# Normalising attention heads on the chip: transposes in place of a round trip through DRAM

## The chip, the core and the metric

The kernel runs on one core of one Trainium2 chip. The metric is the device time of one execution in microseconds (us). The engines of the core are named as the profile names them: PE is TensorE (PEld its weight loads), DVE VectorE, ACT ScalarE, POOL GpSimd and SP SyncE, which only issues transfers. TensorE writes its results to PSUM, eight banks of 128 x 512 floats, and the other memories are SBUF on the core and DRAM beside it.

## The reference

Sixteen sequences of 512 tokens with 256 features pass through a feed-forward block (two shared experts and two of sixteen routed experts), attention with sixteen heads of width 16, and the feed-forward block again. The part that the change touches is the end of attention:

```python
scores = einsum('bhqd,bhkd->bhqk', q, k) / sqrt(16) + bias   # bias: ALiBi, 8 heads look back, 8 ahead
attn = softmax(scores, axis=-1)
out = einsum('bhqk,bhkd->bhqd', attn, v)                     # B=16, H=16, S=512, hd=16
out = out.transpose(0, 2, 1, 3).reshape(B, S, D)
x = x + out @ Wf + bf
```

The kernel divides by the softmax's sum after the product with v. A column of ones beside each head's v gives the sum as a seventeenth row next to the sixteen rows of the head.

## The kernel before, in words

A planner in `schedule` lists the pieces of work with an engine, a cost, a due time, what they need and which buffers they take. `Plan.run` plays these lists through once with those costs and writes an order for each engine. Each engine then executes its order strictly in sequence and waits on semaphores, so a piece that waits holds up all that stands behind it on its engine. PSUM banks are handed out by the planner too: a use has a largest number of banks at a time (`BANKS`: 4 for "fill", 4 for "row", 4 for "score", 1 for "out").

Layer 0's feed-forward of the first six sequences comes first, up to about 400 us. Then follows attention, one sequence b after another, four groups g of four heads each. A group goes through "rows" (scores for the row maximum, PE line 1192, maximum on DVE lines 1623 and 1629), "shift" (the maximum is turned and written into `q_stack` by two small transfers of ACT, line 1412), "scores" (PE 1229, exponential on ACT 1385), "mask" (POOL 1834) and "values" (PE 1249). Between these pieces the planner places all other work: the feed-forward of layer 0 for later sequences and of layer 1 for earlier ones, their routing, their scatters and fetches by POOL, and the tiles of 256 rows of the routed experts ("tile transpose" PE 1124, "tile hidden" PE 1137, "tile out" PE 1149), whose rows and weights come by transfers of SP.

The four heads of a group end in one "out" bank, 32 rows apart: 16 rows of the head, one row of the sum, 15 rows of no use. From there:

- "o put": ACT copies the bank to `o_raw` (line 1393) and issues a transfer of 256 KB to `o_store` in DRAM (1396). There is one `o_raw`, so the next copy waits until this transfer has landed.
- "heads", for each half m of the heads (two groups): ACT waits for both transfers and issues two more (1422, 1425). One gathers the 8 x 16 rows of the heads into `o_pack`, the other spreads each of the 8 rows of sums over 16 rows into `den`. DVE takes the reciprocal of `den` in four pieces of 128 columns (1728), and POOL multiplies (1840).
- "project": PE multiplies both halves of `o_pack` with `w_o` (line 1262, sixteen matmuls), and DVE adds the result to x (1734). Then layer 1's feed-forward of that sequence begins.

After the last sequence the last part of layer 1 stands alone: routing of sequence 15, a table of expert rows, its scatters, zero fills, 33 tiles, fetches and the output.

Of the kernel before, what the change touches and what calls it, by code (L numbers as in the profile page):

```python
# [5 lines left out]
F32 = mybir.dt.float32  # L6
# [8 lines left out]
P = 128  # L15
# [274 lines left out]
def schedule():  # L290
    plan = Plan()
    plan.size.update(x_ffn=2, x_early=len(EARLY), x_att=3, y_tail=4, wide_x=4, wide_w=6, v=2, p0=1, p1=1, p2=1, pair=2, o_raw=1, t_x=3, t_w=3, t_xt=2, t_h=2,
# [187 lines left out]
    for b in range(B):  # L480
        t = start + 16 * b
        for g in range(NG):
# [22 lines left out]
            for c, (u0, u1) in enumerate(SETS):  # L505
# [4 lines left out]
                takes = [bank("out", ("o", b, g), (("o put", b, g), "ACT"))] if c == 0 else []  # L510
                part(s + 0.6, "PE", (1.15, 1.3, 0.75)[c], values, (mask, "POOL"),
                     *[(("v", b, half), "ACT") for half in range(2)], takes=takes, lag=0.3)
            put = "o put", b, g
            part(at + 9.0, "ACT", 1.4, put, (("values", b, g, 2), "PE"),
                 takes=[("o_raw", ("o_raw", b, g), [(put, "ACT landed")])], lag=5.0)
        for m in range(2):
            heads = "heads", b, m
            at = t + 8 * m + 4 + 9.6
            part(at, "ACT", 1.2, heads, (("o put", b, 2 * m), "ACT"), (("o put", b, 2 * m + 1), "ACT"),
                 takes=[(f"o_pack{m}", ("o_pack", b, m), [(("project", b, 1), "PE")]),  # L520
                        ("den", ("den", b, m), [(heads, "POOL")])], lag=6.5)
            for i in range(NT):
                part(at + 0.5 + 0.2 * i, "DVE", 0.85, ("heads", b, m, i), (heads, "ACT"))
            part(at + 1.2, "POOL", 1.27, heads, *[(("heads", b, m, i), "DVE") for i in range(NT)])
# [25 lines left out]
        for half in range(2):  # L550
            project = "project", b, half
            part(t + 6.9 + 0.1 * half, "PE", 1.9, project, *[(("heads", b, m), "POOL") for m in range(2)],
# [24 lines left out]
def build(nc, book, plan, a, out):  # L577
    ctx = ExitStack()
    with ctx:
# [24 lines left out]
        o_store = nc.dram_tensor("o_store", (B, NG, P, S), F32).ap()  # L604
# [37 lines left out]
        den = sb("den", [P, S])  # L642
# [69 lines left out]
        o_full, proj_full, bias_full = signal("o_full"), signal("proj_full"), signal("bias_full")  # L712
        tx_full, tgu_full, ty_full = signal("tx_full"), signal("tgu_full"), signal("ty_full")
# [4 lines left out]
        exp_done, shift_out, o_copied = signal("exp_done"), signal("shift_out"), signal("o_copied")  # L718
        normal = signal("normal")
# [6 lines left out]
        max_done, shift_step, den_done = signal("max_done"), signal("shift_step"), signal("den_done")  # L726
# [545 lines left out]
        def _(act):  # L1272
            def do(name, *of):
# [141 lines left out]
                elif name == "heads":  # L1415
                    b, m = of
                    for i in range(2):
                        act.wait_ge(*o_put[i].at(b, 2 * m + i))
# [494 lines left out]
```

## Time and profile before

| | us |
|---|---|
| median of three runs (lowest, highest) | 2077.43 (2064.16, 2081.83) |
| profiled execution | 2078.23 |
| span of its trace | 2076.5 |

The granted TensorE clock had a mean of 0.876 of full speed. The span runs from the first to the last instruction; the 1.7 us beside it are the start and end of the execution. Sums below are made against 2078.23, which is 0.8 us above the median.

### The profile page before, as it was taken

Reading aid. Unit: us, or ns where it says so; the run is one execution under the profiler, and the core shown is the slowest. Engines: PE = TensorE matmul, PEld = TensorE weight load, DVE = VectorE, ACT = ScalarE, POOL = GpSimd, SP = SyncE. Lnnn points to the kernel's source line nnn. Section 1 sums busy time; section 2 is a strip of 40 time slices with the busy share of each in tenths; the row PEclk is TensorE's granted clock in tenths of the full one; section 3 lists DMA queues with packets and bytes.
Section 4 is the critical chain, followed back from the end, with each engine's and each line's share of the span. In section 5 each row is a group of like instructions: output and inputs, shape, how many; then the busy total and the mean of one; then the engine's idle time right before and its main releaser. Section 6 shows DMA issues by size and latency. Waiting matters only on the chain.

```text
span 2076.5 us, 38761 instructions
## 1 busy us (share of the span) xinstructions
PE 1656.5 (80%) x13132; PEld 1142.2 (55%) x13132; DVE 1341.1 (65%) x3273; ACT 950.4 (46%) x1682; POOL 872.5 (42%) x935
## 2 busy tenths in 40 slices
PE   2768994888898998988887889898887777898481
PEld 2656773555665665654654556565555445565351
DVE  4783555878865656668778667665768865653432
ACT  2334552364554645544444455555554335464240
POOL 1671346563413232435434343333436646131724
PEclk8898997798999999977878999998998788899785
DMA  7367873655877768565468586666746885866994
GB/s 215 122 201 242 282 246 104 141 146 165 232 205 211 222 200 202 152 109 119 102 102 220 152 244 167 192 174 158 181 89 157 241 240 145 243 214 187 338 381 140
DMA packets 303675, 393.81 MB, mean 190 GB/s; under 512 B 38476, under 2 KB 220108, under 8 KB 303452
## 3 DMA queue, kind: packets, MB, share of 16 engines
q1 hardware_dynamic: 236376, 268.08, 48.2%
q0 software_dynamic: 24576, 67.14, 11.0%
q10 hardware_dynamic: 42528, 56.11, 8.6%
q8 instruction: 108, 1.77, 0.4%
q14 instruction: 87, 0.71, 0.1%
HBM read 188.84 MB, written 155.39 MB: 166 GB/s over the span
## 4 chain that ended last, share of the span: by engine, by line
PE 41%; DVE 17%; DMA 16%; issue 9%; SPq 7%; ACT 4%; POOL 4%; ACTq 1%; POOLq 0%; DVEq 0%
PE banks L1137 6%; PE banks L1027 5%; PE banks L1249 5%; PE banks L1028 4%; PE banks L1149 4%; PE banks L1029 4%; PE banks L1229 3%; PE banks L1124 3%; SPq L963 3%; PE banks L1262 3%; PE banks L1192 3%; DMA q_stack<-shift_t 3%; DMA t_w<-expert_w 2%; DVE row_max L1629 2%; DMA t_x<-sorted_x 2%
## 5 line engine op out<-in xcount | busy, mean ns | idle before, releaser
L1385 ACT ACTIVATE p_buf<-banks 128x1024 f32<-128x1024 f32 x320 | 321.5, 1024 | 244.1 <-PE banks L1229 185.8
L1629 DVE TENSOR_REDUCE row_max<-banks 128x2 f32<-128x1024 f32 (+2 forms) x384 | 316.1, 860 | 108.5 <-PE banks L1208 107.2
L1834 POOL TENSOR_SCALAR_AFFINE_SELECT p_buf<-p_buf 128x512 f32<-128x512 f32 x256 | 160.5, 642 | 456.6 <-ACT p_buf L1385 455.6
L1782 POOL DMA_INDIRECT sorted_x<-xn,position x224 | 220.8, 986 | 119.0 <-DVE position L1556 64.8
L1805 POOL DMA_INDIRECT y_tok<-sorted_y,position x192 | 185.0, 963 | 133.6 <-issue 51.4
L1249 PE MATMUL banks<-p_buf,v_rows 128*32 128x512 f32 (+3 forms) x2048 | 200.1, 494 | 21.9 <-POOL p_buf L1834 14.3
L1229 PE MATMUL banks<-q_stack,k_stack 52*128 52x512 f32 (+3 forms) x1024 | 167.6, 399 | 58.0 <-DMA q_stack<-shift_t 29.9
L1192 PE MATMUL banks<-k_stack,q_stack 50*128 50x512 f32 (+3 forms) x1024 | 170.9, 401 | 38.5 <-issue 12.8
L1137 PE MATMUL banks<-t_xt,t_w 128*64 128x128 f32 x2192 | 162.4, 294 | 28.6 <-DMA t_w<-expert_w 24.4
L1354 ACT ACTIVATE t_y<-banks 128x512 f32<-128x512 f32 x203 | 121.0, 597 | 121.7 <-PE banks L1149 104.6
L1340 ACT ACTIVATE t_xt<-banks 128x512 f32<-128x512 f32 x203 | 120.5, 599 | 106.9 <-PE banks L1124 86.8
L1137 PEld LDWEIGHTS banks<-t_xt,t_w 128*64 128x64 f32 x2192 | 127.6, 146 | 67.0 <-issue 35.2
L1682 DVE SCALAR_TENSOR_TENSOR t_g<-t_th,banks 128x128 f32<-128x128 f32 x203 | 57.1, 281 | 164.2 <-ACT t_th L1346 162.1
L1229 PEld LDWEIGHTS banks<-q_stack,k_stack 52*128 52x128 f32 x1024 | 92.3, 210 | 119.6 <-DMA q_stack<-shift_t 35.8
L1812 POOL TENSOR_TENSOR hs_buf<-h_buf,hs_buf 128x512 fp32r<-128x512 f32 x64 | 81.8, 1279 | 163.4 <-ACT hs_buf L1310 162.7
L1192 PEld LDWEIGHTS banks<-k_stack,q_stack 50*128 50x128 f32 x1024 | 96.1, 210 | 98.3 <-issue 59.2
L1728 DVE RECIPROCAL den<-den 128x128 f32<-128x128 f32 x128 | 109.6, 911 | 35.3 <-DMA den<-o_store 35.2
L1027 PE MATMUL banks<-w_down,hs_buf 128*128 128x256 f32 x256 | 86.2, 337 | 54.3 <-POOL hs_buf L1812 51.4
L1124 PE MATMUL banks<-c,t_x 128*128 128x128 f32 x548 | 93.5, 299 | 32.1 <-DMA t_x<-sorted_x 26.5
L1346 ACT ACTIVATE t_th<-banks 128x128 f32<-128x128 f32 x203 | 56.3, 277 | 134.3 <-PE banks L1137 111.5
L1149 PE MATMUL banks<-t_w,t_h 64*128 64x256 f32 x548 | 99.8, 443 | 12.6 <-DVE t_h L1685 10.0
L1249 PEld LDWEIGHTS banks<-p_buf,v_rows 128*32 128x32 f32 x2048 | 52.1, 117 | 92.0 <-issue 62.0
(190 smaller groups left out, 3694.2 us busy)
## 6 DMA issues: line engine op xcount, KB each, us to landing
t_w<-expert_w SPq DMA_DIRECT2D x137, 256.0 KB
t_x<-sorted_x SPq DMA_DIRECT2D x137, 256.0 KB
sorted_y<-t_y SPq DMA_DIRECT2D x137, 256.0 KB
q_stack<-qk_part SPq DMA_DIRECT2D x192, 128.0 KB
k_stack<-qk_part SPq DMA_DIRECT2D x192, 128.0 KB
sorted_x<-zeros SPq DMA_DIRECT2D x69, 256.0 KB, 3.1
p_buf<-expert_w SPq DMA_DIRECT2D x66, 256.0 KB, 5.0
p_buf<-sorted_x SPq DMA_DIRECT2D x66, 256.0 KB, 4.7
```

Source lines behind the costliest of these rows:

```text
L1027: pe.matmul(dst, left(0), right(0), start=first, stop=False, skip_group_check=True)
L1124: ins = pe.transpose(ps[:, RT * d + P * t:RT * d + P * t + P], t_x[i][:, t, P * d:P * d + P], ident32)
L1137: ins = pe.matmul(ps[ME * t:ME * t + ME, P * i:P * i + P], of_half, xt[:, d, P * t:P * t + P], start=(d == 0 and i == 0), stop=(d == ND - ...
L1149: ins = pe.matmul(halves[t][:, 0:D], hidden[at, :], weights[at, ND * P:ND * P + D], start=True, stop=True)
L1192: pe.matmul(ps[:, col:col + k1 - k0], q_stack[at, slot, P * qt:P * qt + P], k_stack[at, slot, k0:k1], start=(n == 0), stop=False, skip_gro ...
L1229: ins = pe.matmul(ps[:, col:col + q1 - q0], k_stack[at, slot, P * kt:P * kt + P], q_stack[at, slot, q0:q1], start=(n == 0), stop=True, ski ...
L1249: ins = pe.matmul(ps[VR * hh:VR * hh + VR, q0:q1], v_rows[b % 2][:, v0:v0 + VR], p_of(u)[:, col:col + q1 - q0], start=(r == 0), stop=(r == 2),
L1385: act.activation(p_buf[c][:, 2 * v - u0:2 * v - u0 + 2, :], psum_two("score", *of)[:, :, :], ACT.Exp).then_inc(*exp_done.step(*of))
L1629: ins = dve.tensor_reduce(largest[:, :, row_tile(g, hh, r), hh // 2], src[:, :, col:col + q1 - q0], X, ALU.max)
L1782: pool.indirect_dma_start(sorted_x[l, group_of(l, b)], bass.IndirectOffsetOnAxis(ap=position[:, b, k, t:t + 1], axis=0), xn[buffer][:, t, ...
L1805: pool.indirect_dma_start(y[:, k, t, :], None, sorted_y[l, g], bass.IndirectOffsetOnAxis(ap=position[:, b, k, t:t + 1], axis=0)).then_inc( ...
L1834: pool.affine_select(blocks, blocks, [[0, GH], [1 if ahead else -1, P]], ALU.is_ge, zero, base=0, channel_multiplier=-1 if ahead else 1).t ...
```

## The change

The path through DRAM is gone, with `o_store`, `den` and all their transfers. ACT still copies the bank to `o_raw` ("o copy"). PE then transposes `o_raw` in four blocks of 128 x 128 into a bank of the use "fill" ("turn"), which gives rows of tokens: 128 tokens times 4 blocks, and in each block 4 heads of 32 columns. DVE takes the reciprocal of the 16 sums of each row and multiplies the heads by it, straight from the bank, into `o_tok` (two instructions). When both groups of a half are there, PE transposes `o_tok` back in four blocks into another fill bank ("heads"), and ACT copies that to `o_pack`. The project piece is as before, and waits for ACT where it waited for POOL.

```diff
-            put = "o put", b, g
-            part(at + 9.0, "ACT", 1.4, put, (("values", b, g, 2), "PE"),
-                 takes=[("o_raw", ("o_raw", b, g), [(put, "ACT landed")])], lag=5.0)
+            copy, turn = ("o copy", b, g), ("turn", b, g)
+            part(at + 9.0, "ACT", 0.62, copy, (("values", b, g, 2), "PE"),
+                 takes=[("o_raw", ("o_raw", b, g), [(turn, "PE")])])
+            takes = [bank("fill", turn, (turn, "DVE"))]
+            if g % 2 == 0:
+                takes.append(("o_tok", ("o_tok", b, g // 2), [(("heads", b, g // 2), "PE")]))
+            part(at + 9.2, "PE", 0.6, turn, (copy, "ACT"), takes=takes, lag=0.3)
+            part(at + 9.2, "DVE", 0.75, turn, (turn, "PE"))
...
-            part(at, "ACT", 1.2, heads, (("o put", b, 2 * m), "ACT"), (("o put", b, 2 * m + 1), "ACT"),
-                 takes=[(f"o_pack{m}", ("o_pack", b, m), [(("project", b, 1), "PE")]),
-                        ("den", ("den", b, m), [(heads, "POOL")])], lag=6.5)
-            for i in range(NT):
-                part(at + 0.5 + 0.2 * i, "DVE", 0.85, ("heads", b, m, i), (heads, "ACT"))
-            part(at + 1.2, "POOL", 1.27, heads, *[(("heads", b, m, i), "DVE") for i in range(NT)])
+            part(at, "PE", 0.6, heads, (("turn", b, 2 * m), "DVE"), (("turn", b, 2 * m + 1), "DVE"),
+                 takes=[bank("fill", heads, (heads, "ACT")),
+                        (f"o_pack{m}", ("o_pack", b, m), [(("project", b, 1), "PE")])], lag=0.3)
+            part(at, "ACT", 0.62, heads, (heads, "PE"))
...
+                elif name == "turn":
+                    b, g = of
+                    pe.wait_ge(*o_copied.at(b, g))
+                    ps = take(piece, turn_step, b, g, "heads")
+                    for t in range(NT):
+                        ins = pe.transpose(ps[:, P * t:P * t + P], o_raw[:, P * t:P * t + P], ident32)
+                    ins.then_inc(*turn_full.step(b, g))
+                elif name == "heads":
+                    b, m = of
+                    for g in (2 * m, 2 * m + 1):
+                        pe.wait_ge(*turn_step.at(b, g, "heads"))
+                    ps = take(piece, o_ready, b, m)
+                    for t in range(NT):
+                        ins = pe.transpose(ps[:, P * t:P * t + P], o_tok[:, t, :], ident32)
+                    ins.then_inc(*heads_full.step(b, m))
...
+                    turned = psum("turn", b, g)[:, :].rearrange("p (t h r) -> p t h r", t=NT, r=VR)
+                    dve.reciprocal(o_rec[:, :, :], turned[:, :, :, HD]).then_inc(*turn_step.step(b, g, "rec"))
+                    dve.wait_ge(*turn_step.at(b, g, "rec"))
+                    at = slice(GH * HD * n, GH * HD * (n + 1))
+                    dve.tensor_tensor(o_tok[:, :, at].rearrange("p t (h d) -> p t h d", d=HD), turned[:, :, :, 0:HD],
+                                      o_rec[:, :, :].unsqueeze(3).broadcast_to((P, NT, GH, HD)), ALU.mult
+                                      ).then_inc(*turn_step.step(b, g, "heads"))
```

The costs that the planner is given differ, so the order of all engines differs from about the first attention sequence on. Three places show it; line numbers are those of each kernel, and the lines of the kernel after are higher by 3 to 18.

On PE, around the project piece of sequence 4 (`o_pack` with `w_o`), the kernel before has scores, the project piece and the values of the next sequence:

```order
L1229 MATMUL banks<-q_stack,k_stack 128x384 x2
L1229 MATMUL banks<-q_stack,k_stack 128x128 x2
L1262 MATMUL banks<-w_o,o_pack 128x256 x8
L1249 MATMUL banks<-p_buf,v_rows 32x512 x4
L1192 MATMUL banks<-k_stack,q_stack 128x256 x4
L1208 MATMUL banks<-cbf 128x2x128 x2
```

The kernel after has there the transposes of `o_raw` (turn of the last group) and of `o_tok` (heads of the second half) ahead of it:

```order
L1261 MATMUL banks<-c,o_raw 128x128 x4
L1232 MATMUL banks<-q_stack,k_stack 128x512 x4
L1269 MATMUL banks<-c,o_tok 128x128 x4
L1232 MATMUL banks<-q_stack,k_stack 128x384 x2
L1232 MATMUL banks<-q_stack,k_stack 128x128 x2
L1232 MATMUL banks<-q_stack,k_stack 128x384 x2
L1232 MATMUL banks<-q_stack,k_stack 128x128 x2
L1252 MATMUL banks<-p_buf,v_rows 32x512 x4
L1280 MATMUL banks<-w_o,o_pack 128x256 x8
```

Project has moved closer to its sequence's last values piece: 9 to 19 pieces of PE behind it, where it was 21 to 32; on PE a turn has a median of 3 pieces between it and the values that it needs, and a heads piece 3 between it and the turn.

On DVE, at the layer-0 result of sequence 6 ("combine", x_att from y_tok), the kernel after has the two instructions of a turn right behind the eight of combine:

```order
L1731 SCALAR_TENSOR_TENSOR shift<-row_max,shift 128x2x8
L1639 TENSOR_REDUCE row_max<-banks 128x2 x3
L1708 SCALAR_TENSOR_TENSOR x_att<-y_tok,share,x_att 128x256 x8
L1741 RECIPROCAL o_rec<-banks 128x16
L1744 TENSOR_TENSOR o_tok<-banks,o_rec 128x4x64
L1470 BN_STATS stats<-x_att 128x6 x4
```

Nine of the 64 turns stand so, directly behind a combine piece. The four reciprocals of `den` stood apart from it before.

On POOL, at the end of the last sequence, the kernel before goes from the last multiplication of `o_pack` to fetches of results (q_room, k_room) and scatters of rows (sorted_x) in turns:

```order
L1840 TENSOR_TENSOR o_pack<-o_pack,den 128x512
L1774 TENSOR_TENSOR rstd_ffn<-var_eps_ffn,minus_half 128x4
L1805 DMA q_room<-sorted_y,position 128x256 x6
L1812 TENSOR_TENSOR hs_buf<-h_buf,hs_buf 128x512
L1782 DMA sorted_x<-xn,position 86272x256 x2
L1805 DMA q_room<-sorted_y,position 128x256
L1782 DMA sorted_x<-xn,position 86272x256 x2
L1805 DMA q_room<-sorted_y,position 128x256
L1782 DMA sorted_x<-xn,position 86272x256 x2
L1805 DMA q_room<-sorted_y,position 128x256
L1782 DMA sorted_x<-xn,position 86272x256 x2
L1812 TENSOR_TENSOR hs_buf<-h_buf,hs_buf 128x512
```

The kernel after scatters first:

```order
L1792 TENSOR_TENSOR rstd_ffn<-var_eps_ffn,minus_half 128x4
L1830 TENSOR_TENSOR hs_buf<-h_buf,hs_buf 128x512
L1800 DMA sorted_x<-xn,position 86272x256 x8
L1830 TENSOR_TENSOR hs_buf<-h_buf,hs_buf 128x512
L1823 DMA q_room<-sorted_y,position 128x256 x16
```

All nine fetches that stood ahead of the last of those eight scatters now stand behind them.

## Rows read from the trace of the kernel before

**Rows 1.** The page: busy time by engine, then the chain that ended last.

```profile
PE 1656.5 (80%) x13132; PEld 1142.2 (55%) x13132; DVE 1341.1 (65%) x3273; ACT 950.4 (46%) x1682; POOL 872.5 (42%) x935
...
PE 41%; DVE 17%; DMA 16%; issue 9%; SPq 7%; ACT 4%; POOL 4%; ACTq 1%; POOLq 0%; DVEq 0%
```

**Rows 2.** Attention stretch: busy PE, PEld, DVE, ACT, POOL; clock, DMA share, GB/s.

```profile
400.00:1900.00 1500.00, 1278.38 (x10299) 848.82 (x10300) 1029.77 (x2276) 745.73 (x1250) 608.22 (x672) 0.89 0.68 178
```

**Rows 3.** The chain in order of time: landings of head transfers (start, us, what).

```profile
472.35 9.85 DMA den<-o_store
...
1084.57 7.13 DMA o_store<-o_raw
...
1376.37 10.65 DMA den<-o_store
...
1711.37 5.31 DMA o_store<-o_raw
```

**Rows 4.** The same chain: reciprocals on DVE, first and last.

```profile
482.23 0.07 DVE den L1728
...
1852.58 3.38 DVE den L1728 x4
```

**Rows 5.** Busy time in the fifteen stretches that these pieces fill, summed.

```profile
sum 95.71, PE 85.47 PEld 57.17 DVE 74.56 ACT 40.07 POOL 31.69; mean PE 5.70 PEld 3.81 DVE 4.97 ACT 2.67 POOL 2.11
```

**Rows 6.** Instruction groups: busy us, mean ns of one, idle before and releasers.

```profile
L1728 DVE RECIPROCAL den<-den 128x128 f32<-128x128 f32 x128 | 109.6, 911 | 35.3 <-DMA den<-o_store 35.2
...
L1124 PE MATMUL banks<-c,t_x 128*128 128x128 f32 x548 | 93.5, 299 | 32.1 <-DMA t_x<-sorted_x 26.5 <-DVE qk_part L1703 3.9 <-DVE act_t L1642 0.4
...
L1642 DVE TENSOR_TENSOR act_t<-banks,act_t 128x512 fp32r<-128x512 f32 x92 | 60.4, 682 | 48.2 <-ACT act_t L1286 44.8 <-issue 3.3
L1051 PE MATMUL banks<-c,xn 128*128 128x128 f32 x352 | 59.8, 317 | 18.3 <-ACT xn L1323 10.9 <-ACT p_buf L1385 3.9 <-DVE h_buf L1664 2.0
...
L1685 DVE TENSOR_TENSOR t_h<-banks,t_g 128x128 f32<-128x128 f32 x203 | 59.1, 291 | 7.0
L1698 DVE SCALAR_TENSOR_TENSOR x_att<-y_tok,share,x_att 128x256 f32<-128x256 f32 x128 | 57.4, 518 | 22.4 <-DMA x_att<-x_store 12.4 <-DMA y_tok<-sorted_y,position 9.9
...
L1840 POOL TENSOR_TENSOR o_pack<-o_pack,den 128x512 f32<-128x512 f32 x32 | 40.9, 1277 | 64.6 <-DVE den L1728 64.3
...
L1528 DVE RECIPROCAL top<-top 128x4 f32<-128x4 f32 x32 | 5.7, 178 | 1.1
```

**Rows 7.** The chain: four transposes at clock 1.00, then in a stretch at 0.66.

```profile
1868.21 0.59 PE banks L1124 x4
...
1890.20 1.06 PE banks L1124 x4
```

**Rows 8.** ACT's issues of head transfers: duration ns min/median/max.

```profile
L1396 ACTq DMA_DIRECT2D o_store<-o_raw x64: 320/322/392, 414.7 to 1873.3; - x64
L1422 ACTq DMA_DIRECT2D o_pack<-o_store x32: 657/662/680, 437.6 to 1877.7; - x32
```

**Rows 9.** Attention stretch, queue of ACT's transfers: packets, MB, share of 16 engines.

```profile
q10 hardware_dynamic: 20216, 34.61, 7.7%
```

**Rows 10.** Attention stretch, who PE waited for: us in total, times, longest.

```profile
PE banks L1229 <- DMA q_stack<-shift_t: 29.9, 15, 4.5
PE banks L1124 <- DMA t_x<-sorted_x: 26.5, 7, 9.5
```

**Rows 11.** Timelines near the end: last head copy on ACT, then PE.

```profile
1872.67 0.60 ACT L1393 ACTIVATE o_raw<-banks 128x512 f32<-128x512 f32 x1 [0.31 <-PE banks L1249]
...
1897.49 3.72 PE L1262 MATMUL banks<-w_o,o_pack 128*128 128x256 f32 x16
...
1939.25 0.55 PE L1027 MATMUL banks<-w_down,hs_buf 128*128 128x256 f32 x1 [20.27 <-POOL hs_buf L1812]
```

**Rows 12.** Timeline of POOL there: a fetch and the next scatter.

```profile
1934.14 0.98 POOL L1805 DMA_INDIRECT q_room<-sorted_y,position  x1 [0.30 <-issue]
1935.42 0.98 POOL L1782 DMA_INDIRECT sorted_x<-xn,position  x1 [0.30 <-issue]
```

More of the change, by code:

```diff
@@ L551, in schedule @@
             project = "project", b, half
-            part(t + 6.9 + 0.1 * half, "PE", 1.9, project, *[(("heads", b, m), "POOL") for m in range(2)],
+            part(t + 6.9 + 0.1 * half, "PE", 1.9, project, *[(("heads", b, m), "ACT") for m in range(2)],
                  takes=[bank("fill", ("proj", b, half), (project, "DVE"))], lag=0.3)
@@ L641, in build @@
         o_pack = sb("o_pack", [P, 2, S])
-        den = sb("den", [P, S])
+        o_tok = sb("o_tok", [P, NT, P])
+        o_rec = sb("o_rec", [P, NT, GH])
         t_x = [sb(f"t_x{i}", [P, 2, D]) for i in range(3)] + [
@@ L749, in build @@
         shift_row = [signal(f"shift_row{i}", 16) for i in range(2)]
-        o_put = [signal(f"o_put{i}", 16) for i in range(2)]
-        o_got = [signal(f"o_got{i}", 16) for i in range(2)]
         def sem(name):
@@ L1272, in _, with do @@
         def _(act):
-            def do(name, *of):
+            def do(piece, name, *of):
                 if name == "transpose":
@@ L1416, in do @@
                     b, m = of
-                    for i in range(2):
-                        act.wait_ge(*o_put[i].at(b, 2 * m + i))
+                    act.wait_ge(*heads_full.at(b, m))
                     if b:
                         act.wait_ge(*proj_full.at(b - 1, 1))
-                    heads = o_store[b, 2 * m:2 * m + 2].rearrange("g (h r) s -> (g h) r s", r=VR)
-                    act.dma_start(o_pack[:, m, :], heads[:, 0:HD, :]).then_inc(*o_got[m].step(b, 0))
-                    if before["den", b, m]:
-                        act.wait_ge(*o_ready.at(*before["den", b, m][1:]))
-                    act.dma_start(den[:, :], heads[:, HD:VW, :].broadcast_to((HB, HD, S))).then_inc(*o_got[m].step(b, 1))
+                    act.activation(o_pack[:, m, :], psum(*piece)[:, :], ACT.Copy).then_inc(*o_ready.step(b, m))
                 elif name == "attention weights":
@@ L1441, in _ @@
             for piece in order["ACT"]:
-                do(*piece)
+                do(piece, *piece)
         @block.vector
@@ L1723, in do @@
                                              ).then_inc(*shift_step.step(b, p, 1))
-                elif name == "heads":
-                    b, m, i = of
-                    dve.wait_ge(*o_got[m].at(b, 1))
-                    part = den[:, P * i:P * i + P]
-                    dve.reciprocal(part, part).then_inc(*den_done.step(b, m, i))
+                elif name == "turn":
+                    b, g = of
+                    m, n = divmod(g, 2)
+                    dve.wait_ge(*turn_full.at(b, g))
+                    if before.get(("o_tok", b, m)) and n == 0:
+                        dve.wait_ge(*heads_full.at(*before["o_tok", b, m][1:]))
+                    turned = psum("turn", b, g)[:, :].rearrange("p (t h r) -> p t h r", t=NT, r=VR)
[5 more added lines that the diff above has]
+                                      ).then_inc(*turn_step.step(b, g, "heads"))
                 elif name == "project":
```

26 lines of the change are left out of this document (9 added, 17 removed).

## The prediction, made before the changed kernel ran

> **What bounds the kernel now.** I read the page's busy times and the shares of its chain first, then busy time in the attention stretch, then what the chain holds of the head path, then the price of single instructions, last who waits near the end. TensorE is busy for 80% of the span and carries 41% of the chain; VectorE has 65% and 17%, transfers have 16% of the chain [rows 1]. In the attention stretch, where all 64 groups are normalised, TensorE is busy for 1278 of 1500 us and VectorE for 1030, at a mean clock of 0.89 [rows 2]. So the bound is TensorE with gaps: 222 us in which it is idle, and more lost where the clock is low. The reader is to see that no single engine is full, so that a saving counts only as far as it closes a gap of TensorE, and an addition to TensorE counts unless it falls into one.
>
> How much of the head path ends last? In the chain stand three landings of the transfer that fills den, 28.7 us together, and four of the transfer that stores o_raw, 25.2 us [rows 3]: 53.9 us. The reciprocals of den stand there in 17 pieces, 31.2 us [rows 4]. These landings and reciprocals, the issues between them counted in, fill fifteen stretches of 95.7 us together, and in them TensorE was busy for 85.5 us [rows 5]. This is the row that makes me careful: while the chain waited for DRAM, TensorE mostly had other work to do.
>
> **The change, part by part.**
>
> *Transposes on TensorE.* 64 turns and 32 heads pieces of four blocks are 384 transposes of 128 x 128. The tiles do the same operation on the same shape: 548 in 93.5 us, 0.171 us each [rows 6], so 384 cost 65.5 us of TensorE. Four take 0.59 us at full clock and 1.06 us where the granted clock was 0.66 [rows 7], so 96 bursts lie between 57 and 102 us. What of it is on the path: at least TensorE's share of the chain, 41%, at most its busy share of the stretch, 85%. I take the middle, 63%: **+41 us**; bounds 0.41 x 57 = +23 and 0.85 x 102 = +87.
>
> *New waits of TensorE.* A turn waits for ACT's copy, a heads piece for VectorE. The nearest rows are two other transposing pieces: those of the normalised x wait for ACT, 18.3 us over 352 / 4 = 88 bursts, 0.21 us each; those of the tiles, without their waits for a transfer, 5.6 us over 137, 0.04 us each [rows 6]. The order leaves a median of three other pieces between need and use, as it does for the first of these, so I take 0.21 us x 96 = 20 us, 63% of it on the path: **+12 us**; bounds +4 and the head-of-line rival below.
>
> *VectorE.* 128 reciprocals go, 109.6 us of busy time [rows 6]. Each of 64 turns brings a reciprocal of 16 columns and a product of 256 columns. A reciprocal took 0.178 us for 4 columns and 109.6 / 128 = 0.856 us for 128, so some 0.244 us for 16 (an estimate on the line between them). A product out of PSUM took 0.29 us for 128 columns and 60.4 / 92 = 0.66 us for 512 [rows 6], so some 0.41 us for 256. 64 x 0.66 = 42 us come, 67 us leave. The chain held 31.2 of the 109.6 us, 28%, so **-19 us**; bounds 0 (TensorE sets the end throughout) and -67. VectorE's wait of 35.2 us for the den transfer [rows 6] goes too; it is priced with the landings.
>
> *Landings.* The 53.9 us leave the chain. If only TensorE's idle time in those stretches comes back it is 95.7 - 85.5 = 10 us, if the chain is read literally 54. The middle is 32; I take **-27 us**, on the side of TensorE's row, because work that TensorE did meanwhile is not saved, while VectorE and POOL stood blocked in their order (35.2 and 64.3 us) and passed that on later.
>
> *Transfers.* 64 + 32 + 32 transfers of 256 KB are 33.6 of the 34.6 MB on ACT's queue in the stretch, which took 7.7% of the 16 engines' time [rows 9], of a mean share of 0.68. What is left has a tenth more room: TensorE waited 29.9 us for the shift rows, which go through the same queue, and 26.5 us for tile rows [rows 10]; a tenth of these 56.4 us is 5.6, of which I count **-4 us**, since another wait may follow at once; bounds 0 and -12, should the shift rows often have stood behind heads transfers.
>
> *ACT and POOL.* ACT loses 64 issues of 0.32 us and 64 of about 0.66 us [rows 8] (the transfer to den taken like that to o_pack), 63 us, and gains 32 copies of 0.6 us, 19 us. It is busy for half of the stretch [rows 2], so I count 0; if ACT were the late one, -44. POOL loses 40.9 us of products and 64.6 us of blocked waiting [rows 6] while busy for 41% of the stretch: 0.
>
> *The end.* After the last values ACT copied at 1872.67 us and the project piece ran at 1897.49, 24.8 us later [rows 11]. The new steps are 0.6 (copy), 0.63 (turn), 0.66 (VectorE), 0.63 (heads) and 0.6 us (copy), some 3 us. Next late are the tiles in between, which TensorE takes in order: project now stands behind 10 pieces, before behind 21. Routing of sequence 15 then starts earlier, and its eight scatters no longer have three fetches of 1.28 us among them [rows 12] nor six ahead, for which TensorE waited 20.3 us at its next product [rows 11]. Fetches that overlapped move into the tiles of the last part and compete there. Between 0 and -22 I take **-15 us**.
>
> Sum: 41 + 12 - 19 - 27 - 4 - 15 = **-12 us**, 2078.2 - 12 = **2066 us** for an execution like the profiled one; the median of the runs lies 0.8 us below it, inside that rounding.
>
> [...]
>
> **The rivals.**
>
> *The chain holds as it stands (2017 us).* Each landing was what ended last, and nothing comes after it at once. Then transposes count with 41% of 65.5 (+27), new waits +4, VectorE -19, landings -54, transfers -4, end -15: -61. For it: seven landings of 5 to 11 us, each a real gap in VectorE or ACT, which work in order. Against it: TensorE's 85.5 of 95.7 us.
>
> *VectorE is the bound (1996 us).* Transposes fall into TensorE's gaps, the whole 67 us of VectorE return, and the end's 15: -82. Against it: VectorE has 470 idle us in the stretch [rows 2].
>
> *TensorE is the bound (2130 us, slower).* Its order is full wherever a transfer was waited for; the transposes are paid in full (+65), new waits +12, and back come only the 10 idle us and the end's 15: +52. It decides if TensorE's idle time in the stretch falls by less than the 65 us that it gains in work.
>
> *Heads wait behind combine (2104 us, slower).* Nine turns stand directly behind the eight instructions of a combine piece on VectorE, 8 x 57.4 / 128 = 3.6 us [rows 6], which itself waits for fetched rows; TensorE stands at heads with all scores behind it. Nine full waits, 32 us, and 0.21 us at the other 87, 18 us, in place of 12: +26 in sum. It decides if TensorE's waits for o_tok exceed some 30 us.
>
> **How the numbers follow.** My forecast, a mixed bound around 2066, gets 0.5, with a range of its own of 2030 to 2100; the literal chain 0.18, VectorE 0.06, TensorE 0.15, combine 0.11. About 1% (21 us) is what a measurement of this kernel, whose three runs spread over 18 us, can tell from no change. Faster by over 1%: the two fast rivals (0.24) and the lower part of the forecast (0.14), 0.38. Slower by over 1%: the two slow rivals (0.26) and a little of the forecast (0.01), 0.27. Within 1%: 0.35. The range is 2012 to 2115: it takes in the literal chain and combine, and leaves out VectorE's case and most of TensorE's, about 0.2.
>
> **What would show it.** In the profile after: 384 transposes in 60 to 70 us of TensorE; VectorE's busy time lower by about 67 us; ACT's queue down to the shift rows in the stretch; TensorE's idle time in attention below 222 us by some 40 if I am right, by 65 or more if the chain or VectorE held, unchanged if TensorE bounds. Waits for o_tok and o_raw on TensorE near 20 us. Project of sequence 15 within some 12 us of the last values, and the last tiles earlier by about 15. The largest risk is the order itself: all other pieces have moved, and a transfer or combine that now stands at a worse place costs or gives as much as the whole sum.

## The result, and the profile after

The changed kernel takes 2008.47 us (median of four runs, 2004.04 to 2012.36), the kernel before on the same chip 2077.02: a ratio of 0.9683, 95% interval 0.9650 to 0.9716. On a second chip, beside the experiments below, it was 0.9707 (0.9641 to 0.9773). I take 0.9695 as its place, 63 us below before. The prediction said 12 us below before and 2066 us; the 2008.47 us lie below its range as well, which began at 2012, and by the middle of the two ratios the time would stand just inside that edge, at 2014. The profiled execution took 2011.37 us, its span 2009.4 us, at a mean granted clock of 0.907 where it was 0.876.

The page's busy times and shares of the chain, to be read against [rows 1]:

```profile
PE 1669.7 (83%) x13516; PEld 1156.2 (58%) x13516; DVE 1265.2 (63%) x3273; ACT 964.5 (48%) x1714; POOL 834.0 (42%) x903
...
PE 47%; DVE 16%; DMA 15%; issue 7%; POOL 5%; SPq 4%; ACT 4%; ACTq 2%; POOLq 0%; DVEq 0%
```

TensorE has 384 instructions more but only 13 us more of busy time: the new ones below take 66.5 us, so the old ones run in 53 us less, at the higher clock. Its idle time over the span falls from 420 to 340 us. The attention stretch, columns as in [rows 2], now ends near 1830 us, and ACT's queue in it, as in [rows 9]:

```profile
400.00:1830.00 1430.00, 1280.64 (x10594) 855.63 (x10595) 954.70 (x2269) 755.41 (x1270) 568.88 (x640) 0.93 0.63 161
```
```profile
q10 hardware_dynamic: 2304, 1.05, 0.4%
```

TensorE's work in the stretch is the same as before, 1281 us against 1278, transposes included, but its idle time is 149 us in place of 222, and the clock 0.93 in place of 0.89. What the new pieces cost, columns as in [rows 6]:

```profile
L1261 PE MATMUL banks<-c,o_raw 128*128 128x128 f32 x256 | 42.6, 291 | 6.0 <-ACT o_raw L1410 3.6 <-DVE row_max L1639 1.3 <-DVE qk_part L1713 1.0
...
L1744 DVE TENSOR_TENSOR o_tok<-banks,o_rec 128x256 f32<-128x256 f32 x64 | 27.2, 424 | 2.2
...
L1269 PE MATMUL banks<-c,o_tok 128*128 128x128 f32 x128 | 23.9, 317 | 5.2 <-DVE o_tok L1744 3.8 <-ACT p_buf L1403 1.4
...
L1435 ACT ACTIVATE o_pack<-banks 128x512 f32<-128x512 f32 x32 | 19.1, 597 | 8.2 <-PE banks L1269 6.8 <-issue 1.4
...
L1741 DVE RECIPROCAL o_rec<-banks 128x16 f32<-128x16 f32 x64 | 16.0, 250 | 16.6 <-PE banks L1261 16.5
```

Who TensorE waited for in the stretch, as in [rows 10]:

```profile
PE banks L1232 <- DMA q_stack<-shift_t: 57.5, 22, 5.9
PE banks L1140 <- DMA t_w<-expert_w: 11.7, 5, 4.9
...
PE banks L1127 <- DMA t_x<-sorted_x: 1.4, 1, 1.4
```

The wait for tile rows has all but gone, the one for the shift rows has doubled. And the end, to be read against [rows 11]: the last head copy, its turn and heads pieces, project, and the product with hs_buf.

```profile
1818.41 0.60 ACT L1410 ACTIVATE o_raw<-banks 128x512 f32<-128x512 f32 x1
```
```profile
1819.49 0.65 PE L1261 MATMUL banks<-c,o_raw 128*128 128x128 f32 x4
1821.59 0.60 PE L1269 MATMUL banks<-c,o_tok 128*128 128x128 f32 x4
1824.22 1.99 PE L1280 MATMUL banks<-w_o,o_pack 128*128 128x256 f32 x8
...
1867.24 0.55 PE L1030 MATMUL banks<-w_down,hs_buf 128*128 128x256 f32 x1 [0.53 <-POOL hs_buf L1830]
```

The last copy comes 54.3 us earlier than before (1872.67). From there to the end of the span it is 191.0 us in place of 203.8. So four fifths of the gain lie ahead of that copy, in attention. Behind it TensorE's wait of 20.3 us for hs_buf has become 0.5 us.

### The profile page after: what moved, and what is told of

Its sections match the earlier page's. It is cut to its first block, busy times and chain, and to the rows that moved or that the text cites. A ratio compares the mean times of both kernels' runs of the same rounds, so it can differ in the third digit from the quotient of the medians.

```text
span 2009.4 us, 39515 instructions
## 1 busy us (share of the span) xinstructions
PE 1669.7 (83%) x13516; PEld 1156.2 (58%) x13516; DVE 1265.2 (63%) x3273; ACT 964.5 (48%) x1714; POOL 834.0 (42%) x903
## 4 chain that ended last, share of the span: by engine, by line
PE 47%; DVE 16%; DMA 15%; issue 7%; POOL 5%; SPq 4%; ACT 4%; ACTq 2%; POOLq 0%; DVEq 0%
PE banks L1140 6%; PE banks L1030 6%; DMA q_stack<-shift_t 5%; PE banks L1031 4%; PE banks L1032 4%; PE banks L1252 4%; PE banks L1232 4%; PE banks L1152 4%; PE banks L1127 3%; PE banks L1280 3%; PE banks L1195 3%; DVE row_max L1639 3%; POOL y_tok L1823 2%; DVE x_att L1708 2%; PE banks L1065 1%
## 5 line engine op out<-in xcount | busy, mean ns | idle before, releaser
L1232 PE MATMUL banks<-q_stack,k_stack 52*128 52x512 f32 (+3 forms) x1024 | 165.7, 389 | 75.0 <-DMA q_stack<-shift_t 57.5
L1252 PE MATMUL banks<-p_buf,v_rows 128*32 128x512 f32 (+3 forms) x2048 | 188.0, 467 | 15.6 <-POOL p_buf L1852 6.6
L1195 PE MATMUL banks<-k_stack,q_stack 50*128 50x512 f32 (+3 forms) x1024 | 161.2, 379 | 19.8 <-DVE act_t L1652 5.9
L1140 PE MATMUL banks<-t_xt,t_w 128*64 128x128 f32 x2192 | 156.2, 287 | 25.0 <-DMA t_w<-expert_w 11.7
L1232 PEld LDWEIGHTS banks<-q_stack,k_stack 52*128 52x128 f32 x1024 | 88.2, 199 | 130.0 <-DMA q_stack<-shift_t 65.3
L1140 PEld LDWEIGHTS banks<-t_xt,t_w 128*64 128x64 f32 x2192 | 122.7, 141 | 62.2 <-issue 43.7
L1195 PEld LDWEIGHTS banks<-k_stack,q_stack 50*128 50x128 f32 x1024 | 88.3, 195 | 83.9 <-issue 42.5
L1364 ACT ACTIVATE t_th<-banks 128x128 f32<-128x128 f32 x203 | 56.4, 278 | 123.1 <-PE banks L1140 95.0
L1127 PE MATMUL banks<-c,t_x 128*128 128x128 f32 x548 | 88.2, 286 | 5.2 <-DVE qk_part L1713 2.8
L1211 PE MATMUL banks<-cbf 64*128 64x256 bf16 (+1 forms) x640 | 88.1, 270 | 0.0
```

Source lines behind the costliest of these rows:

```text
L1127: ins = pe.transpose(ps[:, RT * d + P * t:RT * d + P * t + P], t_x[i][:, t, P * d:P * d + P], ident32)
L1140: ins = pe.matmul(ps[ME * t:ME * t + ME, P * i:P * i + P], of_half, xt[:, d, P * t:P * t + P], start=(d == 0 and i == 0), stop=(d == ND - ...
L1195: pe.matmul(ps[:, col:col + k1 - k0], q_stack[at, slot, P * qt:P * qt + P], k_stack[at, slot, k0:k1], start=(n == 0), stop=False, skip_gro ...
L1232: ins = pe.matmul(ps[:, col:col + q1 - q0], k_stack[at, slot, P * kt:P * kt + P], q_stack[at, slot, q0:q1], start=(n == 0), stop=True, ski ...
L1252: ins = pe.matmul(ps[VR * hh:VR * hh + VR, q0:q1], v_rows[b % 2][:, v0:v0 + VR], p_of(u)[:, col:col + q1 - q0], start=(r == 0), stop=(r == 2),
```

## The experiments

Four theories were held against each other. *Landings*: engines stood, in their order, at the round trip through DRAM. *VectorE*: the work taken off it. *Transfers*: the 33.6 MB and the issues of ScalarE. *Order*: the shorter path lets the planner place all other work better. Each run was timed beside the kernel before on its chip; us are differences of ratios times 2070. A difference of two runs is uncertain by some 10 to 15 us.

### Giving parts of the old cost back to the kernel after

**Transfers.** Behind each o copy and each heads copy of ScalarE, transfers of the old sizes that nobody needs:

```diff
+ act.dma_start(spare_store[b, g], w_o[:, :, :].rearrange("p k n -> p (k n)"))    # behind o copy
+ act.dma_start(spare[:, :], x[:, 0:HD, :])                                        # behind heads
+ act.dma_start(spare[:, :], x[:, HD:VW, :].broadcast_to((HB, HD, S)))             # behind the next o copy
```

> The kernel after, to which ScalarE's queue gets its transfers back: after each o copy it stores 256 KB (from w_o, which never changes) to DRAM, after each heads copy it fetches 256 KB with the access pattern of the old fetch into o_pack, and at the next o copy 256 KB with that of the old spread into den, both from the input x into a spare tile. Only ScalarE waits for them, one transfer later. So 33 MB and 127 issues are back, the dataflow and the order are those of after. Theory transfers (the 33.6 MB and ScalarE's issues were what the change saved, and the shift rows queue behind them): most of the 68 us comes back, 2045 to 2075 us, and TensorE's waits for q_stack from shift_t rise well above 57 us. Theory landings (what was lost was engines that stand at a round trip in their order): these transfers cost little, 2008 to 2020 us.

Measured: 2028.36 us, ratio 0.9804 (0.9746 to 0.9861), 23 us above after. Neither theory's range: a third of the gain goes. TensorE's wait for the shift rows was 59.3 us where it had been 57.5; but the profiled execution took 2018.63 us, only 7 us above that of after, so its trace holds little of the 23.

**VectorE.** One more reciprocal behind each turn, 60.3 us in all:

```diff
+ dve.reciprocal(spare_v[:, :], w_o[:, 0, 0:P])
```

> The kernel after, with one more reciprocal of 128 x 128 on VectorE behind each of the 64 turns, from a constant into a spare tile: some 57 us of VectorE's work, most of the 76 us by which its busy time fell. Theory VectorE (the work taken off it is the gain): 2045 to 2065 us. Theory landings or transfers: about 28% of it, as its share of the chain was before, some 16 us or less: 2008 to 2025 us.

Measured: 2026.34 us, ratio 0.9779 (0.9718 to 0.9840), 17 us above after, 29% of the added work, about what the theories of landings or transfers expected. VectorE is no full bound.

**The place of project.**

```diff
-            part(at, "ACT", 0.62, heads, (heads, "PE"))
+            part(at, "ACT", 0.62, heads, (heads, "PE"), lag=12.0)
```

> The kernel after, with one number changed: the planner believes that a heads copy is usable only 12 us after it ends. The project pieces then stand 21 to 33 pieces behind the last values of their sequence, as they did in the kernel before (21 to 32), where they stand 9 to 19 behind in after; work and dataflow are the same. Theory order (the short path lets the planner place project, and all that hangs on it, earlier): 2030 us or more. Theories landings, transfers, VectorE: 2000 to 2020 us, save for some 12 us at the end, where project of the last sequence comes later.

Measured: 2012.27 us, ratio 0.9722 (0.9663 to 0.9781). From the last head copy to the end it is 197.5 us in place of 191.0, and that copy comes 4.6 us earlier. So the place of project is worth some 6 us at the end and no more in all: it is not where the gain is.

**The transposes, twice.**

```diff
-                    for t in range(NT):
+                    for t in [*range(NT)] * 2:
```

> The kernel after, with each of the 384 transposes done twice into the same place: some 66 us more of TensorE's work at the same places in the same order. This prices the term that the prediction put at +41 us. If it was right, 2045 to 2055 us; if TensorE's work is paid in full, 2070 us or more; if the transposes fall mostly into idle time of TensorE, 2008 to 2030 us, and then the term was too large.

Measured: 2028.85 us, ratio 0.9780 (0.9715 to 0.9845), 18 us above after. The profile shows the doubled work:

```profile
L1261 PE MATMUL banks<-c,o_raw 128*128 128x128 f32 x512 | 73.2, 289 | 5.5 <-ACT o_raw L1410 3.7 <-DVE row_max L1639 1.3 <-DVE qk_part L1713 0.5
L1269 PE MATMUL banks<-c,o_tok 128*128 128x128 f32 x256 | 39.8, 306 | 3.1 <-DVE o_tok L1744 2.4 <-ACT p_buf L1403 0.6
```

384 transposes more are 113.0 - 66.5 = 46.5 us of recorded busy time and cost 18: about 40% of what the rows show. That is the lowest of the three ranges, where the term of +41 was too large, but the uncertainty of the 18 is nearly as large as it is.

### Taking parts of the old cost off the kernel before

**The kernel after once more**, beside the next three:

> The kernel after, unchanged, once more beside the others of this call, so that all compare on one chip. Every theory: a ratio to before of 0.965 to 0.972, some 66 us below before.

Measured: 2015.03 us, ratio 0.9707 (0.9641 to 0.9773), as told above.

**Shorter reciprocals.**

```diff
-                    part = den[:, P * i:P * i + P]
+                    part = den[:, P * i:P * i + 16]
```

> The kernel before, with the reciprocals of den 16 columns wide where they were 128, and the product on GpSimd taken with a constant tile of 0.02 in place of den. So the heads are scaled and not divided; order, transfers and waits are those of before, and some 80 us of VectorE's work are gone. From the run with extra VectorE work (57 us cost 18 to 20 us) theory VectorE as a share expects 25 to 30 us off before; VectorE as the full bound 80 us off; if only the landings counted, 5 us or less off.

Measured: 2057.50 us, ratio 0.9936 (0.9904 to 0.9968): 89.5 us of work less (109.6 became 20.1) bring 13 us, 15%, half of what VectorE as a share was expected to bring.

**Nobody waits for a landing.** The waits go because what follows works on other data:

```diff
-                    act.dma_start(o_store[b, g], o_raw[:, :]).then_inc(*o_put[g % 2].step(b, g))
+                    act.dma_start(o_store[b, g], w_o[:, :, :].rearrange("p k n -> p (k n)")).then_inc(...)
...
-                    for i in range(2):
-                        act.wait_ge(*o_put[i].at(b, 2 * m + i))
...
-                    dve.wait_ge(*o_got[m].at(b, 1))
+                    dve.wait_ge(*o_copied.at(b, 2 * m + 1))
```

> The kernel before with nobody waiting for a head transfer to land: all issues, transfers of the same sizes, reciprocals and products stay in their places in the same order, but the store reads w_o, the fetches read the input x into a spare tile (the second of each pair issued at the next o put), the reciprocals run on a tile of ones behind ScalarE's copy, and the products on zeros. So attention's result is left out of the output. Theory landings (the engines that stood at the round trip in their order): the part of the 66 us that neither the transfers' bytes nor VectorE's work explain, 30 us or more off before, 54 us off if the chain of waits is read literally. If the round trip was hidden behind other work: 10 us or less off.

Measured: 2070.59 us, ratio 0.9967 (0.9936 to 0.9998): 7 us. The 53.9 us of landings have left the chain and next to nothing came of it. Here and in the later runs that leave out attention's result layer 1 works on other values, so that its tokens can be routed otherwise; that too is in the 7 us, and these runs are best held against each other. TensorE's waits in the stretch say where it went:

```profile
PE banks L1231 <- DMA q_stack<-shift_t: 43.9, 15, 6.6
PE banks L1139 <- DMA t_w<-expert_w: 21.0, 6, 6.2
...
PE banks L1126 <- DMA t_x<-sorted_x: 15.0, 4, 6.7
```

The stretch is 400 to 1830 us here and below. The shift rows, waited for 29.9 us before [rows 10], now take 43.9: the wait moved on to the next transfer.

**Other lags for the same path.**

```diff
-                 takes=[("o_raw", ("o_raw", b, g), [(put, "ACT landed")])], lag=5.0)
+                 takes=[("o_raw", ("o_raw", b, g), [(put, "ACT landed")])], lag=6.5)
...
-                        ("den", ("den", b, m), [(heads, "POOL")])], lag=6.5)
+                        ("den", ("den", b, m), [(heads, "POOL")])], lag=10.0)
```

> The kernel before, with two numbers of the planner changed: it believes that the store of o_raw takes 6.5 us to land where it said 5.0, and the fetches of the heads 10 where it said 6.5, which is nearer to the landings in the trace of before. All consumers of the landings move back in their orders by some 4 pieces of TensorE. If the loss was that engines stood at landings which the planner had put too early, 20 us or more off before; if any other order of the same work scatters by as much as the change brought, a move of 20 us or more either way; if neither, within 12 us of before.

Measured: 2065.57 us, ratio 0.9952 (0.9927 to 0.9977): 10 us, so this other order of the old work does not reach the gain.

**No head path at all, in the old order.** Store, fetches, reciprocals and products are gone, project waits for the copies:

```diff
-                            pe.wait_ge(*o_ready.at(b, m))
+                            pe.wait_ge(*o_copied.at(b, 2 * m + 1))
```

> The kernel before, in its own order, with the whole head path left out behind ScalarE's copy to o_raw: no store, no fetches, no reciprocals, no products; project runs on zeros once the copies are there. So attention's result is left out of the output. Theory work: transfers (about 20 us by the run that gave them back), VectorE (about 26 us) and landings (7 us) together, some 50 us or, if they reinforce each other, up to 90 us below before, 1980 to 2020 us; with the transposes' 20 us added this must come near the kernel after. Theory order: the three singly measured pieces at most, 2030 to 2050 us, and the rest of the 66 us is the order's.

Measured: 2005.65 us, ratio 0.9679 (0.9650 to 0.9707): 66 us, more than the singly measured parts.

**The transfers alone.** The run in which nobody waits, with its three kinds of dma_start left out:

> As the run in which nobody waits for head transfers to land, and now these transfers are not issued at all: the reciprocals of a tile of ones and the products on zeros stay in their places. So attention's result is left out of the output. Between that run (7 us below before) and the one with the whole head path left out (68 us below) this tells apart what is the transfers' and what is VectorE's and GpSimd's. Theory transfers (33.6 MB and 63 us of ScalarE's issues): 20 us or more below before, 2030 to 2050 us. Theory VectorE and GpSimd (117 us of reciprocals, 41 us of products and the wait of GpSimd between): 10 us or less further below before, 2055 to 2066 us.

Measured: 2026.32 us, ratio 0.9784 (0.9737 to 0.9831). It is even a little below the range that theory transfers gave it. This is the run that decides. Not waiting brought 7 us, not issuing brings 38 more; VectorE's and GpSimd's work, the step from here to the run before, 22. TensorE's waits:

```profile
PE banks L1231 <- DMA q_stack<-shift_t: 30.4, 14, 4.3
PE banks L1139 <- DMA t_w<-expert_w: 18.1, 5, 5.5
...
PE banks L1126 <- DMA t_x<-sorted_x: 5.8, 3, 2.4
```

The three fall from 79.9 to 54.3 us, though more of the work lies in the stretch. Over the whole span TensorE does the same 13132 instructions in both. With the transfers, then without:

```profile
PE 1658.3 (80%) x13132; PEld 1142.6 (55%) x13132; DVE 1344.1 (65%) x3275; ACT 949.7 (46%) x1682; POOL 872.9 (42%) x935
```
```profile
PE 1643.1 (81%) x13132; PEld 1136.6 (56%) x13132; DVE 1345.4 (66%) x3275; ACT 948.8 (47%) x1682; POOL 873.6 (43%) x935
```

The spans are 2078.2 and 2034.4 us. Of these 43.8 us between the two profiled executions, 28.6 are idle time of TensorE, whose waits for transfers, all lines together, fall by 28.3 us; the other 15.2 are busy time, at a mean granted clock of 0.884 where it was 0.875. How the landings of expert weights moved stands in the lines of that tile: the issues on SyncE (duration in ns, min/median/max), then the time to landing. With the transfers:

```profile
L931 SPq DMA_DIRECT2D t_w<-expert_w x118: 333/346/2424, 515.6 to 1824.6; - x118
...
DMA to landing us min/median/max: 2.6/4.3/15.3
```

Without them:

```profile
L931 SPq DMA_DIRECT2D t_w<-expert_w x127: 333/346/850, 515.0 to 1828.6; - x127
...
DMA to landing us min/median/max: 2.6/4.0/9.4
```

The median moves by 7%, the longest by 5.9 us. TensorE waited for six of these landings in the one stretch and five in the other. That it meets the late ones is seen, in one execution of each, for the shift rows in the chain (start, us, what). With the transfers ten of their landings stand there between 400 and 1900 us or just ahead, 68.2 us, among them:

```profile
967.81 9.78 DMA q_stack<-shift_t
...
1232.87 10.25 DMA q_stack<-shift_t
...
1499.02 9.24 DMA q_stack<-shift_t
```

Without them there are seven, 43.2 us, the longest:

```profile
1213.14 7.52 DMA q_stack<-shift_t
```

### Bytes, or the engine that issues them

**The same bytes through SyncE's queue**, ScalarE issuing none, on top of the run without transfers:

```diff
+ # behind each of the first 128 tile puts, by turns
+ sp.dma_start(o_store[k // NG, k % NG], w_o[:, :, :].rearrange("p k n -> p (k n)"))
+ sp.dma_start(spare[:, :], x[:, HD:VW, :].broadcast_to((HB, HD, S)) if k % 2 else x[:, 0:HD, :])
```

> As the run without head transfers (2026 us), with 128 transfers of the same sizes and patterns given back through SyncE's queue: one behind each of the first 128 tile puts, stores from w_o and fetches of x into a spare tile by turns. ScalarE issues none of them. Attention's result is left out of the output as there. If the bytes are what the transfers cost (their room in the 16 engines and DRAM): 2050 us or more, back near the run that issues them and waits for none (2.2% above). If it was ScalarE's time, or its queue: within 10 us of 2026.

Measured: 2073.91 us, ratio 1.0028 (0.9997 to 1.0058): all of it is back, and a little more.

**ScalarE's time alone**, 60.9 us of copies where the issues stood:

```diff
+ act.activation(spare[:, 0:n], w_o[:, :, :].rearrange("p k n -> p (k n)")[:, 0:n], ACT.Copy)
```

> As the run without head transfers (2026 us), with ScalarE given work of the issues' length in their place: a copy of 160 columns at each o put (about 0.32 us), one of 512 columns (0.6 us) at each heads piece and one at the next o put, some 58 us in all, from a constant into a spare tile, and no transfer. Attention's result is left out of the output as there. If ScalarE's time was the cost: 2050 us or more. If bytes or the queue: within 10 us of 2026. If each is half: 2035 to 2045 in both runs.

Measured: 2024.23 us, ratio 0.9800 (0.9758 to 0.9841): 3 us above the run without transfers, within the uncertainty. So it is the transfers themselves and not ScalarE's time. The shift rows stayed on ScalarE's queue in both runs, and TensorE waited longer for them with the bytes on SyncE's queue (first line) than without (second):

```profile
PE banks L1246 <- DMA q_stack<-shift_t: 38.7, 18, 6.3
```
```profile
PE banks L1231 <- DMA q_stack<-shift_t: 30.1, 16, 4.5
```

The Trainium skill, "DMA: Bandwidth & Descriptors", section "Issuing engines are not separate DMA queues", says that transfers of all issuing engines interleave on the same 16 DMA engines. These runs agree: 2071 us through ScalarE's queue, 2074 through SyncE's (ratios 0.9967 and 1.0028). That SyncE's own issues, which stand ahead of tile loads there, cost a part of the 2074 is not excluded.

### The order

**The old costs told to the planner** of the kernel after:

```diff
-            part(at + 9.0, "ACT", 0.62, copy, (("values", b, g, 2), "PE"),
-                 takes=[("o_raw", ("o_raw", b, g), [(turn, "PE")])])
+            part(at + 9.0, "ACT", 1.4, copy, (("values", b, g, 2), "PE"),
+                 takes=[("o_raw", ("o_raw", b, g), [(turn, "PE"), (copy, "ACT landed")])], lag=5.0)
...
+            part(at, "ACT", 1.2, heads, (heads, "PE"), takes=[("den", ("den", b, m), [(old, "POOL")])], lag=6.5)
+            for i in range(NT):
+                part(at + 0.5 + 0.2 * i, "DVE", 0.85, ("old", b, m, i), (heads, "ACT"))
+            part(at + 1.2, "POOL", 1.27, old, *[(("old", b, m, i), "DVE") for i in range(NT)])
```

> The kernel after, with the planner told the costs and lags of before for the head path on top of its own: the o copy at 1.4 us and usable 5 us later, the heads copy at 1.2 us and 6.5 us later, four pieces of 0.85 us on VectorE and one of 1.27 us on GpSimd that do nothing when they come up. Work and dataflow are those of after, the order is again one that leaves room for the old path (project 27 to 40 pieces behind the last values). Theory work (the removed instructions, transfers and waits are the gain): 2008 to 2022 us. Theory order (the cheaper, shorter path lets the planner place everything else better): 2040 us or more.

Measured: 2044.41 us, ratio 0.9858 (0.9828 to 0.9888), 34 us above after. The order counts: this one is worse than after's own, and no better than that of before, which follows.

**The new work in exactly the old order:**

```diff
+                    if self.forced and part[2][0] != self.forced[n][len(self.order[n])]:
+                        continue
```

> The work of the kernel after in the order of the kernel before: the planner is made to keep, on every engine, exactly the order that it wrote for before, with the new pieces put in by that order's own times (turn 1 us behind the o copy's start, heads 2 us behind the second turn, a median of 4 pieces of TensorE between each and what it needs; 3 in after). Project stands 23 to 35 pieces behind the last values. What this lies below before is the gain of the work and dataflow, what it lies above after is the gain of the new order. Theory work: 2008 to 2020 us. Theory order: 2045 us or more. By the two runs before this one (the order with the old costs at 2044, the head path left out at 2006) both count about half: 2030 to 2045 us.

Measured: 2028.91 us, ratio 0.9800 (0.9757 to 0.9844): 41 us below before, 22 above after. Some two thirds of the gain are work and dataflow, a third is the order. A part of that third is at the end: TensorE still waits there for hs_buf, as in before, and from the last head copy to the end of the span it is 199.4 us where it is 191.0 in after:

```profile
1892.56 0.55 PE L1340 MATMUL banks<-w_down,hs_buf 128*128 128x256 f32 x1 [20.48 <-POOL hs_buf L2140]
```

**Two other orders for the new work**, first the lag of the shift rows, then later due times:

```diff
-            part(at + 3.9, "ACT", 1.1, out, (out, "PE"), lag=3.4)
+            part(at + 3.9, "ACT", 1.1, out, (out, "PE"), lag=4.6)
```
```diff
-            part(at + 9.2, "PE", 0.6, turn, (copy, "ACT"), takes=takes, lag=0.3)
-            part(at + 9.2, "DVE", 0.75, turn, (turn, "PE"))
+            part(at + 10.4, "PE", 0.6, turn, (copy, "ACT"), takes=takes, lag=0.3)
+            part(at + 10.4, "DVE", 0.75, turn, (turn, "PE"))
...
-            at = t + 8 * m + 4 + 9.6
+            at = t + 8 * m + 4 + 11.2
```

> The kernel after with one planner number changed: the shift rows are believed to land 4.6 us after their issue where it said 3.4. Work and dataflow are those of after, the order differs everywhere. If the order gain of after (some 23 us against the same work in the order of before) comes from the cheaper path in the plan, any such order keeps it: 2000 to 2018 us, and TensorE's waits for the shift rows fall below 57 us. If after had a lucky order: 2022 us or more.

Measured: 1985.87 us, ratio 0.9584 (0.9544 to 0.9623), below both ranges. TensorE's wait for the shift rows:

```profile
PE banks L1232 <- DMA q_stack<-shift_t: 20.7, 10, 5.4
```

> The kernel after with the due times of the new pieces moved back in the plan (turn by 1.2 us, heads by 1.6), so that other work goes ahead of them. The second draw of an order for the same work. If the order gain comes from the cheaper path in the plan: 2000 to 2018 us. If after had a lucky order: 2022 us or more.

Measured: 1996.01 us, ratio 0.9636 (0.9594 to 0.9679), a little below its range too. After had no lucky order; both others are better, the first by 4.2% against before.

**The same number in the kernel before** (the lag of the shift rows, 4.6):

> The kernel before with the one planner number that brought the kernel after from 2012 to 1986 us: the shift rows believed to land 4.6 us after their issue in place of 3.4. Work and dataflow are those of before; this is also a third order for the work of before (its own gave 2070, the one with longer head lags 2066). If the number helps any order, 2045 to 2055 us, and the change's gain is the same for either number. If the orders of before all stand within some 12 us, whatever the number, 2058 to 2080 us, and no order of the old work reaches the new one's.

Measured: 2083.48 us, ratio 1.0103 (1.0058 to 1.0149): slower, and just above both ranges. Three orders of the old work lie at 0.995, 1 and 1.010, four of the new one at 0.958, 0.964, 0.9695 and 0.972, and the two that kept an order made for the old path at 0.980 and 0.986.

## Why the prediction was wrong, step by step

The runs give a ladder from before to after: landings -7, transfers -38, VectorE's and GpSimd's old work -22, all new work +25 (from the run without head path to the new work in the old order), new order -22. That is -64, against 63 measured; each step is uncertain by some 10 us. Against it the forecast gave 34 us too little gain to the transfers, 22 to the order and 3 to VectorE, and 28 too much cost to transposes and new waits; the 20 us too many for landings and the 15 of the end, which the ladder holds inside its steps, hid a part of that. The steps of the forecast against it:

- **Transfers (-4, bounds 0 and -12): the step that failed.** It is -38 in the old order, and +23 when given back in the new one. The error is in "a tenth of these 56.4 us": a tenth more room was right for the median landing (4.3 to 4.0 us), but the waits come from late landings (the longest 15.3 down to 9.4 us; shift rows in the chain 10.3 down to 7.5), and there those transfers made up 25.6 of 79.9 us. The term had no place either for busy time that comes back at a higher clock, 15.2 us in the two profiled executions.
- **Transposes (+41, bounds +23 and +87): too large.** Their size was right (66.5 us against 65.5), their share on the path was not: the middle between the chain's share and the busy share stood for 63%. Doubling them cost 18 us, and all new work together, 43.2 us of VectorE included, 25 in the ladder, where 53 had been counted for transposes and new waits alone.
- **Landings (-27, bounds -10 and -54): too large.** They are worth 7 us (0 to 13). TensorE's 85.5 busy of 95.7 us [rows 5] had said 10, and I should have stayed there.
- **The order**, named as the largest risk and given no term: -22. Some 8 of it lie behind the last head copy, where the wait for hs_buf went from 20.5 to 0.5 us; which pieces make the rest is open. It is not the place of project.
- **VectorE (-19):** about right. Busy time fell by 76 us (67 predicted); 15% of 89.5 us in the old order and 29% of 60.3 us in the new one were paid, which makes 11 to 22.
- **New waits (+12 from 20 us):** o_tok and o_raw stand with 7.4 us in the rows above; a few more us lie before other pieces. Smaller than forecast.
- **ACT (0):** right within the uncertainty, 60.9 us of its time cost 3 us. **POOL (0)** was not measured by itself.
- **The end (-15):** -12.8, in the profiled executions. Project came 5.8 us after the last copy's start, within the 12 that were forecast.
- **The sign by TensorE's idle time:** in attention it was to fall by some 40 us if the forecast held, by 65 or more if the chain or VectorE did. It fell by 73, and both these rivals were wrong all the same: the sign could not tell them from a large gain by transfers and order.

Of the rivals, the literal chain came nearest in time (2017) for a reason that did not hold: its landings were worth 7 us, not 54. Heads waiting behind combine did not happen (3.8 us in all for o_tok). TensorE as the bound, paid in full, is ruled out by the doubled transposes and by those 73 us. VectorE as the bound is ruled out by its two runs: by the rule of the Trainium skill, "Perfetto Trace Analysis", section "Identifying the Most-Contended Engine", VectorE (65%, TensorE's weight loads 55% [rows 1]) was the engine to relieve first; here 60 us more of it cost 17 us and the transposes once more, 46.5 us, cost 18, so within the uncertainty neither engine's work had the higher price.

## What to carry to other kernels

Before the bytes that a change removes are priced by the mean share of the DMA engines, look at the longest landings of all other transfers, and at how many of them the bound engine waits for. Do not credit a landing in the chain of waits until you know which transfer is late next. Where a planner writes the order, time two or three orders of the same work before a difference of 1% is put down to the change.

## What the runs showed of the hardware that was not expected

- 33 MB of transfers that nobody waited for cost 38 us of 2070 in the old kernel when ScalarE issued them, some 50 when SyncE did, and 23 in the new kernel. In the old one their queue took 7.9% of the 16 engines' time in the stretch, without them 0.4%, at a mean share of 0.68 against 0.63.
- The granted clock was higher where TensorE waited less: 0.876 before, 0.907 after, with 66.5 us more of transposes in it, and TensorE's busy time grew by only 13 us.
- A reciprocal of 16 columns on VectorE took 0.212 us in SBUF and 0.250 from PSUM; 128 columns in SBUF took 0.91 to 0.94.
